# Queries, keys and values of an attention block from fp16 high and low halves in place of fp32 matmuls

## The chip, the cores and the metric

The kernel runs on one core of a Trainium2 chip (TensorE for matmuls, VectorE, ScalarE and GpSimd for elementwise work, SyncE for DMA queues). The metric is the device time of one execution in microseconds (us), lower is better. A run of the profiler shows the same program with each engine's instructions.

## What is computed

In short, a small vision block on 8 images of 512 tokens with 256 channels, and one class token each:

```python
h = einsum('bhid,oi,od->bho', x, weighted_sum, weight)      # tokens, 8 x 512 x 256
h = concatenate([broadcast(cls_tok), h], axis=1)
# attention among the 16 heads of one token, each 16 wide
z = layernorm(h)
q, k, v = (einsum('bnc,oc->bno', z, w_qkv) + b_qkv) split in 3, as (token, head, 16)
p = softmax(einsum('bnhd,bngd->bnhg', q, k) * 256 ** -0.5, axis=-1)
h = h + einsum('bnc,oc->bno', rearrange(einsum('bnhg,bngd->bnhd', p, v)), w_out) + b_out
# mixture of 8 experts, top 2, on layernorm(h)
h = h + sum over the two experts of weight * ((silu(z2 Wg + bg) * (z2 Wu + bu)) Wd + bd)
```

## The kernel before

The program has three stages, one after the other: `attend_stage` (tokens, attention, output projection, routing, and the splitting of the experts' weights), `expert_stage` (40 tiles of 256 routed rows) and `combine_stage`. The change is in the first alone.

`attend_stage` keeps all of h in SBUF as 33 row tiles of 128 rows: tile 32 (`CLS`) is the class token, the others are worked in pairs. `pair_of(g)` gives the tiles of group g: the class tile for g = 0, then two tiles each, 17 groups. A loop over steps i = -1 to 18 is written out by hand on each engine, in that engine's own order, and semaphores tie the orders together. In step i the engines work at once on

- tokens of the pair of group i + 2 (`tokens`, L776, eight accumulated fp32 matmuls for each tile), its mean and variance (`layer_stats`, L929), GpSimd's root (`root`, L489) and the norm (`layer_norm`, L940, tile z1),
- queries, keys and values of group i + 1: z1 is transposed (`transpose_z1`, L688), copied from PSUM by ScalarE (`copy_z1t`, L572), multiplied (`queries`, `keys`, `make_v`, L751 to L774), and the queries and keys are split in fp16 halves by ScalarE (`high`, L581) and VectorE (`low`, L947), stacked by DMAs and put in order by VectorE (`reorder`, L1072),
- attention of group i in `NB` = 8 bursts of four blocks: `logits` (L701, fp16, to one of two PSUM banks), the row maxima on VectorE (`largest`, L953), the maxima turned and sent back as two more rows (`turn_max`, `split_max`, `store_max`), then `keyed` (L721), the exponential on ScalarE (`exponent`, L592) and `values` (L737, fp32),
- output projection and residual of earlier tiles (`project`, `residual`), the second norm, and for an odd step from 5 on the routing of one image (`router_exp`, `route`, `weights_of`, `ranking`, `slots_of`, `scatter`),
- the experts' weights: in an even step VectorE takes the largest value (`weight_size`) and GpSimd reduces it over the partitions (`weight_max`, L518), in an odd step VectorE makes scales of it (`weight_scale`), ScalarE the high half (`split_high`, L617) and VectorE the low half (`split_low`, L1093).

"Step i" below is this i; "even" and "odd" go by it. TensorE's order in a full step is: transposes of the first tile, burst 0, transposes of the second, burst 1, then the four groups of queries and keys (c = 0, 1 of each) with bursts 2 to 5 between them, tokens with bursts 6 and 7, `turn_max`, values' first tile, the rest of the tokens, then `keyed` and `values` of the eight bursts by turns, with values' second tile behind the second `keyed`. A burst of logits from the third on waits until VectorE has reduced the burst two before it (L709). The third `values` waits for the third exponential (L742).

In short, ScalarE's order at the end of a full step, and VectorE's in the middle of one:

```python
# ScalarE, L654                        # VectorE, L1165
for n in ahead[1:2]:                   layer_stats, copy_v(0), layer_norm of ahead[0]
    copy_h(n)                          row_low, copy_rl, route
for b, x in enumerate(todo):           weight_size (even) or split_low (odd)
    exponent(i, x)                     weights_of
    if b in (3, 5): copy_attt          layer_stats, layer_norm of ahead[1]; copy_v(1)
```

`wqk` (queries and keys) and `wv` hold the weights in fp32. In the setup VectorE takes the largest query and key weight and bias (L1108), GpSimd reduces them over the partitions (L526), and VectorE scales the weights by powers of two in eight instructions (L1126) and copies those of the values (L1113).

Of the kernel before, what the change touches and what calls it, by code (L numbers as in the profile page):

```python
# [206 lines left out]
def attend_stage(nc, banks, kept, x_t, cls, tok_w, tok_ws, w_qkv, b_qkv, w_o, b_o, w_router, w_gu, h, att_dram,  # L207
# [9 lines left out]
    with ExitStack() as ctx:  # L217
# [8 lines left out]
        wqk = sb("wqk", [P, KC, 2, 2, P])  # L226
        wv = sb("wv", [P, KC, C])
# [11 lines left out]
        mags = sb("mags", [P, 2, 3, 2])  # L239
        qk_scale = sb("qk_scale", [P, 4, 2])  # L240
# [6 lines left out]
        z1t = sb("z1t", [P, KC, 2 * P])  # L247
# [66 lines left out]
        stats_done, eps_added, rstd_done, z1_done = sem("stats_done"), sem("eps_added"), sem("rstd_done"), sem("z1_done")  # L314
        z1t_done, z1t_copied = sem("z1t_done"), sem("z1t_copied")
# [172 lines left out]
        def _(pool):  # L488
# [33 lines left out]
            pool.memset(half[:, :], -0.5).then_inc(filled, 1)  # L522
            pool.memset(qs1[:, :, :], 0.0).then_inc(staged, 1)
# [16 lines left out]
            pool.tensor_copy(id16[:, :], id32[:, :]).then_inc(cast, 1)  # L540
# [17 lines left out]
        def _(act):  # L558
# [12 lines left out]

            def copy_z1t(g, tau):  # L572
# [3 lines left out]
                src = Z1T_BANK[:, 0:KC * P].rearrange("p (c m) -> p c m", c=KC)  # L576
# [46 lines left out]
            act.wait_ge(masks_stored, 16 * 4)  # L623
            for i in range(-1, LAST + 2):
# [15 lines left out]
                for n in ahead[0:1]:  # L640
                    copy_h(n)
                for g in routed_in(i):
                    router_exp(g)
                if not full:
                    for n in ahead[1:2]:
                        copy_h(n)
                    for n in atts:
                        copy_attt(n)
# [4 lines left out]
                else:  # L653
                    for n in ahead[1:2]:  # L654
                        copy_h(n)
                    for b, x in enumerate(todo):
                        exponent(i, x)
                        if b in (3, 5):
                            for n in atts[b // 2 - 1:b // 2]:
                                copy_attt(n)  # L660
# [4 lines left out]
        def _(pe):  # L665
# [22 lines left out]
            def transpose_z1(n):  # L688
                u = nth(n)
                pe.wait_ge(z1_done, u + 1)  # L690
# [60 lines left out]
            def queries(g, c):  # L751
# [3 lines left out]
                for k in range(KC):  # L755
                    last = pe.matmul(QV_BANK[:, c * 2 * P:(c + 1) * 2 * P], wqk[:, k, 0, c, :], z1t[:, k, :], start=k == 0, stop=k == KC - 1)
# [3 lines left out]
            def keys(g, c, y_before, rl_before):  # L760
# [3 lines left out]
                for k in range(KC):  # L764
                    last = pe.matmul(KY_BANK[:, c * 2 * P:(c + 1) * 2 * P], wqk[:, k, 1, c, :], z1t[:, k, :], start=k == 0, stop=k == KC - 1)
# [3 lines left out]
            def make_v(g, v):  # L769
                pe.wait_ge(q_split, 2 * g + 2)  # L770
                wait(pe, v_copied, 2 * g + v)
                for k in range(KC):
                    last = pe.matmul(QV_BANK[:, v * C:(v + 1) * C], z1t[:, k, v * P:(v + 1) * P], wv[:, k, :], start=k == 0, stop=k == KC - 1)
# [51 lines left out]
            pe.wait_ge(consts, 16)  # L825
            pe.wait_ge(qk_ready, 1)
# [99 lines left out]
        def _(dve):  # L926
# [13 lines left out]
            def layer_norm(n):  # L940
# [3 lines left out]
                wait(dve, z1t_done, u - 1)  # L944
                dve.tensor_scalar(z1[:, s, :], h[:, n, :], mv[:, s, 0:1], rstd[:, s, 1:2], ALU.subtract, ALU.mult).then_inc(z1_done, 1)

# [22 lines left out]
            def copy_v(g, v):  # L969
                dve.wait_ge(v_done, 2 * g + v + 1)  # L970
                wait(dve, v_stored, 16 * 2 * g)
                dve.tensor_tensor(vs[:, v, :], QV_BANK[:, v * C:(v + 1) * C], bv[:, :], ALU.add).then_inc(v_copied, 1)
# [135 lines left out]
            for k in range(KC):  # L1108
                dve.tensor_reduce(mags[:, 0, k, :], raw[:, k, 0:2 * C].rearrange("p (t c) -> p t c", t=2), AX.X, ALU.max,
                                  apply_absolute_value=True).then_inc(mags_done, 1)  # L1110
            dve.tensor_reduce(mags[:, 0, 2, :], bqk[:, :, :], AX.X, ALU.max, apply_absolute_value=True).then_inc(mags_done, 1)
            for k in range(KC):
                dve.tensor_copy(wv[:, k, :].rearrange("p (g d) -> p g d", g=NH), raw[:, k, 2 * C:].rearrange("p (d g) -> p g d", g=NH))  # L1113
# [6 lines left out]
            chain.link(dve.tensor_scalar(inv, size, 2.0 / QS, 2.0 ** -9, ALU.mult, ALU.max))  # L1120
# [416 lines left out]
```

## Time and profile before

| | |
|---|---|
| median of 3 runs | 1123.7 us (1119.75 to 1124.67) |
| the profiled execution | 1124.17 us, with a span of 1121.9 us |
| TensorE, matmuls | 952.1 us busy (85% of the span) |
| TensorE, weight loads | 761.4 us (68%) |
| VectorE | 536.7 us (48%) |
| ScalarE | 371.3 us (33%) |
| GpSimd | 229.1 us (20%) |
| mean granted clock of TensorE | 0.897 of full speed |

The span is that of the recorded instructions; the execution's own time is 2.3 us longer. Busy time of TensorE is modelled and includes the tail of each matmul, so neighbouring matmuls overlap in it; the distance between two starts says what one costs. An fp32 matmul of the program stands as two MATMUL records. "Idle before ... <- X" tells what ended an engine's idle time. The attention stage fills the span up to some 700 us.

### The profile page before, as it was taken

Reading aid. Unit: us, or ns where it says so; the run is one execution under the profiler, and the core shown is the slowest. Engines: PE = TensorE matmul, PEld = TensorE weight load, DVE = VectorE, ACT = ScalarE, POOL = GpSimd, SP = SyncE. Lnnn points to the kernel's source line nnn. Section 1 sums busy time; section 2 is a strip of 40 time slices with the busy share of each in tenths; the row PEclk is TensorE's granted clock in tenths of the full one; section 3 lists DMA queues with packets and bytes.
Section 4 is the critical chain, followed back from the end, with each engine's and each line's share of the span. In section 5 each row is a group of like instructions: output and inputs, shape, how many; then the busy total and the mean of one; then the engine's idle time right before and its main releaser. Section 6 shows DMA issues by size and latency. Waiting matters only on the chain. (4 is left out here: it accounts for less than half of the span.)

```text
span 1121.9 us, 20839 instructions
## 1 busy us (share of the span) xinstructions
PE 952.1 (85%) x6430; PEld 761.4 (68%) x6431; DVE 536.7 (48%) x1285; ACT 371.3 (33%) x695; POOL 229.1 (20%) x303
## 2 busy tenths in 40 slices
PE   1789999998999999999889730999999999999920
PEld 1657777776777767767667420788888888888820
DVE  4366766675757657657571322233333333333316
ACT  0113333333333333333432111344444444444410
POOL 2000011041410413204131133122222222222210
PEclk9879999899998989989885555899999999999975
DMA  5435453363633635335230114862111111111029
GB/s 162 136 95 161 102 173 66 83 198 91 202 75 80 197 90 178 78 97 160 53 104 20 48 38 159 324 223 66 58 59 50 56 48 53 56 56 58 19 83 367
DMA packets 143542, 123.97 MB, mean 111 GB/s; under 512 B 82968, under 2 KB 118079, under 8 KB 140272
## 3 DMA queue, kind: packets, MB, share of 16 engines
q1 hardware_dynamic: 132256, 101.97, 31.1%
q0 software_dynamic: 6976, 16.89, 4.3%
q10 hardware_dynamic: 4240, 4.20, 1.1%
q8 instruction: 41, 0.67, 0.2%
q14 instruction: 29, 0.24, 0.1%
HBM read 68.72 MB, written 42.58 MB: 99 GB/s over the span
## 5 line engine op out<-in xcount | busy, mean ns | idle before, releaser
L1376 DVE SCALAR_TENSOR_TENSOR hid<-bank,bu,sg 128x256 f32<-128x256 f32 x160 | 77.4, 484 | 218.3 <-ACT sg L1334 218.3
L1398 PE MATMUL bank<-zt,gu 128*128 128x256 f16 x640 | 175.8, 275 | 3.2 <-DMA down<-in_w_down 3.2
L1399 PE MATMUL bank<-zt,gu 128*128 128x256 f16 x640 | 175.7, 275 | 0.0
L1400 PE MATMUL bank<-zt,gu 128*128 128x256 f16 x640 | 175.6, 274 | 0.0
L1409 PE MATMUL bank<-down,hid 128*128 x640 | 159.9, 383 | 0.0
L1334 ACT ACTIVATE sg<-bank,bg,inv_scale 128x256 f32<-128x256 f32 x160 | 90.3, 564 | 179.4 <-PE bank L1400 151.1
L748 PE MATMUL bank<-vb,prob 128*128 128x96 f32 x1026 | 147.5, 292 | 1.0 <-ACT prob L596 1.0
L1313 POOL DMA_INDIRECT expert_out<-yw,zg x80 | 78.8, 985 | 310.2 <-ACT yw L1342 298.0
L748 PEld LDWEIGHTS bank<-vb,prob 128*128 128x128 f32 x1026 | 131.7, 201 | 12.2 <-issue 2.5
L783 PE MATMUL bank<-wtok,xs 128*128 128x256 f32 x512 | 137.2, 407 | 0.0
L596 ACT ACTIVATE prob<-bank,att_scale 128x512 f32<-128x512 f32 (+1 forms) x129 | 86.6, 684 | 107.2 <-PE bank L732 107.2
L1409 PEld LDWEIGHTS bank<-down,hid 128*128 128x128 f32 x640 | 112.2, 190 | 11.4
L958 DVE TENSOR_REDUCE nmx<-bank 128x4 f32<-128x512 f32 (+1 forms) x129 | 86.6, 684 | 46.5 <-PE bank L713 46.2
L783 PEld LDWEIGHTS bank<-wtok,xs 128*128 128x128 f32 x512 | 97.1, 202 | 15.6 <-issue 1.4
L713 PE MATMUL bank<-kst,qst 56*128 56x128 f16 x513 | 55.1, 233 | 28.8 <-DVE nmx L958 19.2
L713 PEld LDWEIGHTS bank<-kst,qst 56*128 56x128 f16 x513 | 31.1, 99 | 69.8 <-DVE nmx L958 38.8
L513 POOL DMA_INDIRECT routed<-zx,slot x66 | 66.0, 1000 | 42.5 <-ACT zx L609 23.2
L1399 PEld LDWEIGHTS bank<-zt,gu 128*128 x640 | 63.1, 99 | 15.3
L1398 PEld LDWEIGHTS bank<-zt,gu 128*128 x640 | 63.0, 98 | 13.7 <-issue 4.9
L1400 PEld LDWEIGHTS bank<-zt,gu 128*128 x640 | 63.1, 99 | 7.7
L1366 DVE SCALAR_TENSOR_TENSOR ye<-bank,inv_scale,bd 128x256 f32<-128x256 f32 x80 | 35.0, 479 | 62.1 <-PE bank L1409 62.1
L502 POOL TENSOR_SCALAR rstd<-mv 128x1 f32<-128x1 f32 (+1 forms) x33 | 29.4, 892 | 167.3 <-DVE mv L999 167.3
(164 smaller groups left out, 1167.3 us busy)
## 6 DMA issues: line engine op xcount, KB each, us to landing
xs<-in_x_t SPq DMA_DIRECT2D x32, 512.0 KB, 6.7
zg<-routed SPq DMA_DIRECT2D x40, 258.0 KB, 2.6
gu_in<-in_w_gu SPq DMA_DIRECT2D x8, 1024.0 KB, 7.3
gu_halves<-gu SPq DMA_DIRECT2D x8, 1024.0 KB, 5.3
gu<-gu_halves SPq DMA_DIRECT2D x8, 1024.0 KB, 5.5
eo<-expert_out SPq DMA_DIRECT2D x8, 1024.0 KB, 13.8
qs<-hl SPq DMA_DIRECT2D x102, 64.0 KB
ks<-hl SPq DMA_DIRECT2D x102, 64.0 KB, 2.6
```

The source lines that it names most:

```text
L596: act.activation(prob[:, x % PR, :, :].rearrange("p j m -> p (j m)")[:, 0:cols], L_BANK[x % 2][:, 0:cols], ACT.Exp, scale=att_scale[:, :]) ...
L713: last = pe.matmul(L_BANK[x % 2][:, j * P:(j + 1) * P], qst[r, s, k % KB, :], kst[r, s, k % KB, :], start=True, stop=True)
L748: last = pe.matmul(dst, prob[:, x % PR, j, :], pair, start=True, stop=True)
L783: last = pe.matmul(H_BANK[:, 0:C], xs[:, n % XR, c * P:(c + 1) * P], wtok[:, c, :], start=c == 0, stop=c == XC - 1)
L958: dve.tensor_reduce(nmx[:, b * BLK:b * BLK + blocks], L_BANK[x % 2][:, 0:blocks * P].rearrange("p (j m) -> p j m", j=blocks), AX.X, ALU.ma ...
L1313: pool.indirect_dma_start(out=expert_out[:, :], out_offset=bass.IndirectOffsetOnAxis(ap=zg[:, s, t, ROW - 1:ROW].bitcast(U32), axis=0), in ...
L1334: act.activation(sg[:, c, :], GU_BANK[c][:, 0:TR], ACT.Silu, scale=inv_scale[:, bass.ds(e, 1)], bias=bg[:, bass.ds(e * MC + c, 1)]).then_i ...
L1376: dve.scalar_tensor_tensor(hid[:, s % 2, c, :], GU_BANK[c][:, TR:2 * TR], bu[:, bass.ds(e * MC + c, 1)], sg[:, c, :], ALU.add, ALU.mult).t ...
L1398: pe.matmul(dst, hi, z_hi, start=k == 0, stop=False)
L1399: pe.matmul(dst, hi, z_lo, start=False, stop=False)
L1400: last = pe.matmul(dst, lo, z_hi, start=False, stop=k == KC - 1)
L1409: last = pe.matmul(Y_BANK[t][:, 0:C], hid[:, s % 2, c, t * P:(t + 1) * P], down[:, bass.ds(e * (MC * C) + c * C, C)], start=c == 0, stop=c ...
```

## The change

Queries, keys and values are computed as high x high + low x high + high x low, with fp16 halves of the normalized rows and of the weights, in place of fp32 products. ScalarE makes the high half of z1 (`z1_halves`), VectorE the low half (`z1_rest`), TensorE transposes four fp16 blocks of 128 columns in place of two fp32 ones, ScalarE copies them all to `z1t`, and each accumulation group has six fp16 matmuls in place of two fp32 ones. The setup scales the weights of the values as well, puts each block of weights in order in `worder` and splits it in two. The identity in fp16 is cast earlier on GpSimd.

```diff
@@ setup of tiles
-        wqk = sb("wqk", [P, KC, 2, 2, P])
-        wv = sb("wv", [P, KC, C])
+        wqk = sb("wqk", [P, KC, 2, 2, 2, P], F16)
+        wv = sb("wv", [P, KC, 2, C], F16)
+        inv_v = sb("inv_v", [P, 1])
+        worder = sb("worder", [P, C])
-        z1t = sb("z1t", [P, KC, 2 * P])
+        z1h = sb("z1h", [P, 2, 2 * C], F16)
+        z1t = sb("z1t", [P, 2 * KC, 2 * P], F16)
@@ GpSimd
             pool.memset(half[:, :], -0.5).then_inc(filled, 1)
+            pool.wait_ge(consts, 16)
+            pool.tensor_copy(id16[:, :], id32[:, :]).then_inc(cast, 1)
@@ ScalarE
+            def z1_halves(n):
+                u = nth(n)
+                act.wait_ge(z1_done, u + 1)
+                wait(act, z1t_done, u - 1)
+                act.activation(z1h[:, u % 2, 0:C], z1[:, u % 2, :], ACT.Copy).then_inc(z1_high, 1)
...
             act.wait_ge(masks_stored, 16 * 4)
+            z1_halves(CLS)
...
                 for n in ahead[0:1]:
                     copy_h(n)
+                for n in ahead[0:1]:
+                    z1_halves(n)
...
                     for b, x in enumerate(todo):
                         exponent(i, x)
+                        if b == 1:
+                            for n in ahead[1:2]:
+                                z1_halves(n)
@@ TensorE
-                for c in range(KC):
-                    last = pe.transpose(Z1T_BANK[:, c * P:(c + 1) * P], z1[:, u % 2, c * P:(c + 1) * P], id32[:, :])
+                for c in range(2 * KC):
+                    last = pe.transpose(Z1T_BANK[:, 0:KC * P].bitcast(F16)[:, c * P:(c + 1) * P], z1h[:, u % 2, c * P:(c + 1) * P], id16[:, :])
...
-                    last = pe.matmul(QV_BANK[:, c * 2 * P:(c + 1) * 2 * P], wqk[:, k, 0, c, :], z1t[:, k, :], start=k == 0, stop=k == KC - 1)
+                    dst = QV_BANK[:, c * 2 * P:(c + 1) * 2 * P]
+                    pe.matmul(dst, wqk[:, k, 0, 0, c, :], z1t[:, k, :], start=k == 0, stop=False)
+                    pe.matmul(dst, wqk[:, k, 0, 0, c, :], z1t[:, KC + k, :], start=False, stop=False)
+                    last = pe.matmul(dst, wqk[:, k, 0, 1, c, :], z1t[:, k, :], start=False, stop=k == KC - 1)
@@ VectorE
+            def z1_rest(n):
+                u = nth(n)
+                dve.wait_ge(z1_high, u + 1)
+                dve.tensor_tensor(z1h[:, u % 2, C:2 * C], z1[:, u % 2, :], z1h[:, u % 2, 0:C], ALU.subtract).then_inc(z1_low, 1)
...
-                    for c in range(2):
-                        dve.tensor_scalar(wqk[:, k, t, c, :].rearrange("p (d h) -> p d h", d=HD),
-                                          raw[:, k, t * C:(t + 1) * C].rearrange("p (h c d) -> p c d h", c=2, d=HD)[:, c, :, :],
-                                          up[:, t:t + 1], None, ALU.mult)
+                    for c in range(2):
+                        chain.link(dve.tensor_scalar(ordered[:, c, :, :], src[:, c, :, :], up[:, t:t + 1], None, ALU.mult))
+                    full_ = worder[:, :].rearrange("p (c m) -> p c m", c=2)
+                    chain.link(dve.tensor_copy(wqk[:, k, t, 0, :, :], full_))
+                    chain.link(dve.tensor_tensor(wqk[:, k, t, 1, :, :], full_, wqk[:, k, t, 0, :, :], ALU.subtract))
...
                 for n in z2s:
                     row_low(n)
+                for n in ahead[0:1]:
+                    z1_rest(n)
...
                     reorder(i + 1, qs1, q_stacked, qst, q_ordered)
+                for n in ahead[1:2]:
+                    z1_rest(n)
```

Keys and values are changed as the queries are. `z1_rest` of a pair's first tile stands behind `row_low`, of its second behind the first `reorder`. Line numbers below in rows of the changed kernel are its own.

ScalarE in the second part of a full odd step, from the copy of the first token tile (h) on. Before:

```order
L590 ACTIVATE h<-bank 128x256
L615 ACTIVATE ex<-below 128x32
L590 ACTIVATE h<-bank 128x256
L596 ACTIVATE prob<-bank,att_scale 128x512 x4
L570 ACTIVATE attt<-bank 128x256
L596 ACTIVATE prob<-bank,att_scale 128x512 x2
```

After:

```order
L601 ACTIVATE h<-bank 128x256
L581 ACTIVATE z1h<-z 128x256
L626 ACTIVATE ex<-below 128x32
L601 ACTIVATE h<-bank 128x256
L607 ACTIVATE prob<-bank,att_scale 128x512 x2
L581 ACTIVATE z1h<-z 128x256
L607 ACTIVATE prob<-bank,att_scale 128x512 x2
L575 ACTIVATE attt<-bank 128x256
L607 ACTIVATE prob<-bank,att_scale 128x512 x2
```

The four exponentials (prob) that stood together have the second tile's high half (z1h) between the second and the third.

TensorE from burst 1 of a step (L713, then L731) over the first group of queries (L756, then L775 to L777). Before:

```order
L693 MATMUL bank<-id,z 128x128 x2
L713 MATMUL bank<-kst,qst 128x128 x4
L756 MATMUL bank<-z1t,wqk 128x256 x2
L713 MATMUL bank<-kst,qst 128x128 x4
L756 MATMUL bank<-z1t,wqk 128x256 x2
```

After:

```order
L711 MATMUL bank<-id,z1h 128x128 x4
L731 MATMUL bank<-kst,qst 128x128 x4
L775 MATMUL bank<-z1t,wqk 128x256
L776 MATMUL bank<-z1t,wqk 128x256
L777 MATMUL bank<-z1t,wqk 128x256
L775 MATMUL bank<-z1t,wqk 128x256
L776 MATMUL bank<-z1t,wqk 128x256
L777 MATMUL bank<-z1t,wqk 128x256
L731 MATMUL bank<-kst,qst 128x128 x4
```

Two fp32 matmuls between bursts have become six fp16 ones, and two transposes four.

VectorE in the setup, over the query weights. Before:

```order
L1122 SCALAR_TENSOR_TENSOR att_scale<-qk_scale 128x1
L1126 TENSOR_SCALAR wqk<-gu_in,qk_scale 128x128 x4
L1129 TENSOR_SCALAR bqk<-bqk,qk_scale 128x2
L1126 TENSOR_SCALAR wqk<-gu_in,qk_scale 128x128 x4
L1129 TENSOR_SCALAR bqk<-bqk,qk_scale 128x2
L945 TENSOR_SCALAR z<-h,mv,rstd 128x256
```

After, the query weights (each instruction behind the first scaling waits for the one ahead):

```order
L1156 SCALAR_TENSOR_TENSOR att_scale<-qk_scale 128x1
L1162 TENSOR_SCALAR worder<-gu_in,qk_scale 128x128 x2
L1164 CAST wqk<-worder 128x256
L1165 TENSOR_TENSOR wqk<-worder,wqk 128x256
L1162 TENSOR_SCALAR worder<-gu_in,qk_scale 128x128 x2
L1164 CAST wqk<-worder 128x256
L1165 TENSOR_TENSOR wqk<-worder,wqk 128x256
L1166 TENSOR_SCALAR bqk<-bqk,qk_scale 128x2
```

Each two scalings, once straight into wqk, go into worder now and are followed by a cast and a subtraction; key weights and value weights (two rounds of a scaling, a cast and a subtraction) come in the same way before the norm.

## Rows read from the trace of the kernel before

**Rows 1.** Stretches, steps 7, 8, 9, 11: length, engines' busy us, granted clock, DMA.

```profile
261.39:297.86 36.47, 32.55 (x226) 25.10 (x226) 25.21 (x75) 13.69 (x26) 5.31 (x9) 1.00 0.47 124
297.86:330.22 32.36, 31.98 (x217) 24.72 (x216) 21.06 (x40) 11.62 (x24) 12.79 (x16) 1.00 0.46 140
330.22:368.54 38.32, 35.49 (x226) 26.74 (x224) 25.22 (x75) 13.62 (x26) 5.30 (x9) 0.91 0.45 119
...
400.91:440.43 39.52, 36.90 (x226) 27.68 (x224) 25.22 (x75) 13.73 (x26) 5.31 (x9) 0.87 0.41 108
```

**Rows 2.** Timeline of TensorE, step 10: start us, us.

```profile
369.49 0.41 PE L693 MATMUL bank<-id,z 128*128 128x128 f32 x2 [0.24 <-ACT z1t L579]
...
370.37 1.13 PE L756 MATMUL bank<-z1t,wqk 128*128 128x256 f32 x4
371.43 0.39 PE L713 MATMUL bank<-kst,qst 56*128 56x128 f16 x4
371.76 1.13 PE L756 MATMUL bank<-z1t,wqk 128*128 128x256 f32 x4
...
381.02 1.03 PE L773 MATMUL bank<-wv,z1t 128*128 128x256 f32 x4
381.89 1.89 PE L783 MATMUL bank<-wtok,xs 128*128 128x256 f32 x8
```

**Rows 3.** Expert stage: TensorE's timeline, then weight loads on the page.

```profile
749.85 0.61 PE L1431 MATMUL bank<-id,zg 128*128 128x128 f16 x8
...
753.06 0.27 PE L1398 MATMUL bank<-zt,gu 128*128 128x256 f16 x1
753.17 0.27 PE L1399 MATMUL bank<-zt,gu 128*128 128x256 f16 x1
...
L1399 PEld LDWEIGHTS bank<-zt,gu 128*128 x640 | 63.1, 99 | 15.3
```

**Rows 4.** Durations: ScalarE's copies, one source line, groups, VectorE's reduction.

```profile
369.93 0.38 ACT L579 ACTIVATE z1t<-bank 128x256 f32<-128x256 f32 x1 [0.59 <-PE bank L693]
...
L1349 ACT ACTIVATE zt<-bank x40: 1024/1024/1025, 700.2 to 1063.4; 128x1024 f16<-128x1024 f16 x40
...
L604 ACT ACTIVATE zx<-z 128x256 f16<-128x256 f32 x24 | 8.7, 419 | 0.0
...
L958 DVE TENSOR_REDUCE nmx<-bank 128x4 f32<-128x512 f32 (+1 forms) x129 | 86.6, 684 | 46.5 <-PE bank L713 46.2
```

**Rows 5.** Timeline, step 9, first half: VectorE, TensorE (start us, us).

```profile
336.47 0.15 DVE L1085 TENSOR_SCALAR gmax<-gmax 128x1 uint32<-128x1 uint32 x1 [3.19 <-POOL gmax L520]
...
338.18 0.39 PE L713 MATMUL bank<-kst,qst 56*128 56x128 f16 x4 [2.22 <-DVE nmx L958]
```

**Rows 6.** Timeline, step 9, second half: VectorE, ScalarE, TensorE.

```profile
351.99 0.17 DVE L1019 COPY rl<-bank 128x16 f32<-128x16 f32 x1 [0.26 <-PE bank L808]
...
359.12 0.41 DVE L945 TENSOR_SCALAR z<-h,mv,rstd 128x256 f32<-128x256 f32 x1 [1.00 <-POOL rstd L496]
...
356.51 0.69 ACT L596 ACTIVATE prob<-bank,att_scale 128x512 f32<-128x512 f32 x1 [1.21 <-PE bank L732]
...
358.18 1.10 PE L748 MATMUL bank<-vb,prob 128*128 128x96 f32 x8
```

**Rows 7.** Timeline, steps 10 and 2: second tile's norm, third exponential or values.

```profile
388.62 0.41 DVE L945 TENSOR_SCALAR z<-h,mv,rstd 128x256 f32<-128x256 f32 x1 [0.99 <-POOL rstd L496]
...
389.24 0.69 ACT L596 ACTIVATE prob<-bank,att_scale 128x512 f32<-128x512 f32 x1 [1.21 <-PE bank L732]
...
120.66 0.41 DVE L945 TENSOR_SCALAR z<-h,mv,rstd 128x256 f32<-128x256 f32 x1 [0.99 <-POOL rstd L496]
...
119.59 1.13 PE L748 MATMUL bank<-vb,prob 128*128 128x96 f32 x8
```

**Rows 8.** Timeline of VectorE, setup.

```profile
14.44 1.03 DVE L1126 TENSOR_SCALAR wqk<-gu_in,qk_scale 128x128 f32<-128x128 f32 x4
...
20.87 0.72 DVE L945 TENSOR_SCALAR z<-h,mv,rstd 128x256 f32<-128x256 f32 x1 [4.19 <-POOL rstd L496]
```

More of the change, by code:

```diff
@@ L238, in attend_stage @@
         half = sb("half", [P, 1])
[L239 to L240 removed]
+        mags = sb("mags", [P, 2, 3, 3])
+        qk_scale = sb("qk_scale", [P, 4, 3])
         att_scale = sb("att_scale", [P, 1])
@@ L657, in _ @@
                         exponent(i, x)
+                        if b == 1:
+                            for n in ahead[1:2]:
+                                z1_halves(n)
                         if b in (3, 5):
@@ L764, in keys @@
                 for k in range(KC):
-                    last = pe.matmul(KY_BANK[:, c * 2 * P:(c + 1) * 2 * P], wqk[:, k, 1, c, :], z1t[:, k, :], start=k == 0, stop=k == KC - 1)
+                    dst = KY_BANK[:, c * 2 * P:(c + 1) * 2 * P]
+                    pe.matmul(dst, wqk[:, k, 1, 0, c, :], z1t[:, k, :], start=k == 0, stop=False)
+                    pe.matmul(dst, wqk[:, k, 1, 0, c, :], z1t[:, KC + k, :], start=False, stop=False)
+                    last = pe.matmul(dst, wqk[:, k, 1, 1, c, :], z1t[:, k, :], start=False, stop=k == KC - 1)
                 if c == 1:
@@ L772, in make_v @@
                 for k in range(KC):
-                    last = pe.matmul(QV_BANK[:, v * C:(v + 1) * C], z1t[:, k, v * P:(v + 1) * P], wv[:, k, :], start=k == 0, stop=k == KC - 1)
+                    dst, high_ = QV_BANK[:, v * C:(v + 1) * C], z1t[:, k, v * P:(v + 1) * P]
+                    pe.matmul(dst, high_, wv[:, k, 0, :], start=k == 0, stop=False)
+                    pe.matmul(dst, high_, wv[:, k, 1, :], start=False, stop=False)
+                    last = pe.matmul(dst, z1t[:, KC + k, v * P:(v + 1) * P], wv[:, k, 0, :], start=False, stop=k == KC - 1)
                 last.then_inc(v_done, 1)
@@ L825, in _ @@
             pe.wait_ge(consts, 16)
+            pe.wait_ge(cast, 1)
             pe.wait_ge(qk_ready, 1)
@@ L1124, in _ @@
                 for k in range(KC):
+                    src = raw[:, k, t * C:(t + 1) * C].rearrange("p (h c d) -> p c d h", c=2, d=HD)
+                    ordered = worder[:, :].rearrange("p (c d h) -> p c d h", c=2, d=HD)
                     for c in range(2):
[L1126 to L1130 removed]
+                        chain.link(dve.tensor_scalar(ordered[:, c, :, :], src[:, c, :, :], up[:, t:t + 1], None, ALU.mult))
+                    full_ = worder[:, :].rearrange("p (c m) -> p c m", c=2)
+                    chain.link(dve.tensor_copy(wqk[:, k, t, 0, :, :], full_))
+                    chain.link(dve.tensor_tensor(wqk[:, k, t, 1, :, :], full_, wqk[:, k, t, 0, :, :], ALU.subtract))
+                dve.tensor_scalar(bqk[:, t, :], bqk[:, t, :], up[:, t:t + 1], None, ALU.mult)
+            for k in range(KC):
+                chain.link(dve.tensor_scalar(worder[:, :].rearrange("p (g d) -> p g d", g=NH), raw[:, k, 2 * C:].rearrange("p (d g) -> p g d", g=NH),
+                                             up[:, 2:3], None, ALU.mult))
+                chain.link(dve.tensor_copy(wv[:, k, 0, :], worder[:, :]))
+                chain.link(dve.tensor_tensor(wv[:, k, 1, :], worder[:, :], wv[:, k, 0, :], ALU.subtract))
+            dve.tensor_copy(mags[:, 0, 0, 0:1], inv_v[:, :]).then_inc(qk_ready, 1)
             layer_norm(CLS)
+            z1_rest(CLS)
             dve.wait_ge(tok_in, 16 * 2)
```

23 lines of the change are left out of this document (11 added, 12 removed).

## The prediction, made before the changed kernel was run

> **What bounds the kernel now.** I read the page first, then the table of stretches by step, the timeline of one even and one odd step, and the setup. A step i of the attention stage handles 256 rows in each of several phases: a new pair's query, key and value products, the attention of the pair before, tokens and rows of others. In an even step TensorE is the bound: 31.98 us busy of 32.36, at the full granted clock [rows 1]. An odd step has the same products and takes 36.47 to 39.52 us, because it stands still once for some 2.2 us. Where the granted clock then falls (mean 0.91 and 0.87) a step costs 38.32 and 39.52; the one where it stays at 1.00 costs 36.47 [rows 1]. The steps call for different sums.
>
> **The products themselves.** One accumulation group of queries or keys is two fp32 matmuls, four records in the trace. Between two fp16 bursts of logits it takes 371.43 - 370.37 = 1.06 us, and the burst behind it, which is followed by fp32 again, 0.33 [rows 2]. After the change it is six fp16 matmuls of 256 columns. The expert stage runs exactly these, one every 0.11 us (753.06 to 753.17) with a weight load for each [rows 3]: 0.66 us, so 0.40 less. An fp16 transpose takes 0.06 us in a row of eight (0.61 with the tail of the last) [rows 3], and by the same pitch a burst of four logits that no longer stands before fp32 takes 0.22 in place of 0.33. For the four groups of queries and keys with three such bursts that is 4 x 0.40 + 3 x 0.11 = 1.9 us. The group of values between fp32 tokens takes only 381.89 - 381.02 = 0.87 now [rows 2] and would take 0.66 and two changes of type at about 0.1: nothing. The one between logits and fp32 values gains 0.3 with its burst; both together 0.25.
>
> Against that: fp16 transposes write 512 halves per row tile, where ScalarE now copies 256 words in 0.38. Its fp16 copy of 1024 took 1.024 [rows 4], so 512 take about 0.60 on the line between the two. Two such copies lie open on the path, since the second transposes wait for the first copy (idle 0.24) and the queries for the second [rows 2]: 0.43, and 0.15 for the change of type ahead, 0.6 in all. An even step nets 1.9 - 0.6 + 0.25 = 1.55, and VectorE does not yet stop it: the seventh burst needs the fifth reduction, which ends after five of 0.69 [rows 4] and four operations of 256 columns at 0.42, 5.1 us, while TensorE by the sums above comes to that burst 6.8 us after the first.
>
> At this point a rule speaks against the change. The rows show a 99 ns weight load for each of these matmuls, and starts that are still 0.11 apart [rows 3]; so the load lies under the matmul before. The Trainium skill (TensorE: Matmul & The Clock Gate, Part 3, on what overlaps) says that a weight load overlaps matmuls in flight only when it goes to another row group; all of these use the full array. By that rule the six matmuls would cost their loads as well, and it is the last rival below. The trace disagrees with it here.
>
> **An odd step's first half is not TensorE's.** At the end of an even step GpSimd turns to an all-reduce of the largest expert weight. VectorE has its result only at 336.47, after 3.19 us of idle, makes scales, and only then reduces the third burst; the fifth burst starts at 338.18 after 2.22 us of idle [rows 5]. This chain hangs on the previous step's end, not on queries. Whatever the products save ahead of 338.18 becomes more idle, about 3.1 us in place of 2.2. I take 0 for this half. The seventh burst hangs on the same chain, through ScalarE's high half of expert weights, then the high and low halves of the queries, so the last key group's gain is swallowed too.
>
> **The new wait in the second half.** This is the term that decides. The change puts the fp16 high half of the second row tile's normalized rows (z1_halves) in ScalarE's fixed order behind the second exponential of the step. ScalarE takes what follows only afterwards. In odd steps from the fifth on, VectorE's order puts routing, the low half of the expert weights and the router's weights ahead of that tile's norm. In step 9 the norm starts at 359.12 and ends at 359.53, but the third exponential runs at 356.51, and TensorE takes its values at 358.18 [rows 6]. After the change: the norm ends about 0.2 later, since the first tile's low half (0.42) goes in ahead of the read of router logits at 351.99, which had 0.26 of idle before it; then 0.42 for the high half, by the like copy [rows 4], and 0.69 for the exponential. The values start at about 360.95 in place of 358.18. They would otherwise start 0.3 earlier, so TensorE idles 3.1 us and the step loses 2.8. From there to the end of step 9 TensorE has no slack, and nothing gives it back. Steps 5, 7, 9, 11 and 13 are alike: 5 x 2.8 = **+14.0**. Step 15 has no tile ahead: 0.
>
> In an even step the norm ends at 389.03 and the third exponential is at 389.24 [rows 7]. The high half pushes it to about 389.65, and 0.15 to 0.2 of it reaches TensorE. Even steps 4 to 14: 6 x -1.4 = **-8.4**.
>
> Step 2 has the split of the output bias on VectorE, and its norm starts only at 120.66, where TensorE took the values at 119.59 [rows 7]. The same count gives about 3.8 of idle against 1.6 gained: **+2.3**. There VectorE also waits for ScalarE's high half before the first low half, 0.5, as it does in steps 1 and 3. Step 3: 1.6 gained, 0.8 back: **-0.8**. Step 1 runs half its first part at the low clock, where the groups gain twice as much: 2.5 gained, 0.9 back, **-1.6**.
>
> **The clock after the new idle.** Idle of 2.2 us was followed by the low clock in most odd steps, and a step with it cost 38.32 - 36.47 = 1.85 to 39.52 - 36.47 = 3.05 more [rows 1]. The new idle is longer and ahead of dense work. I take 2.5 for each: six places (steps 2, 5, 7, 9, 11, 13), **+15.0**. In step 7, which keeps the full clock now, the first idle grows from 2.2 to 3.1 and should lose it too: **+2.3**. Bounds for a place: 0, as in step 7, and 3.05, as in step 11.
>
> **Setup.** Eight scalings of query and key weights take VectorE 1.03 us for each four; the class tile's norm comes after 4.19 us of idle, when GpSimd has its root [rows 8]. The change makes of it a chain with a wait behind each instruction: eight quarters at 0.36, four casts at about 0.34, four subtractions at 0.46, and two rounds for values, 8.5 us in place of 2.1; with wider maxima and scales 1.0 more. The cover is 4.2, so the norm is 3.5 later. On the same path follow the high half, the low half and two longer copies, 1.4 less 0.3 of transposes. The first queries start 4.6 later. The first two rounds of queries and keys run mostly at the low clock and give back 1.6. Together **+3.0** (1 to 5); the cast of the identity goes ahead of two of GpSimd's memsets, which are long done when the queries start, and costs nothing.
>
> **Sum.** 3.0 - 1.6 + 2.3 - 0.8 - 8.4 + 14.0 + 15.0 + 2.3 = 25.8. The profiled execution took 1124.2 us, 0.5 over the median of the three runs; 1124.2 + 25.8 = **1150.0 us**. The expert stage and the tail keep their instructions: 0.
>
> **Rivals.**
> 1. *The wait does not bite*: ScalarE's high half does not hold the exponentials, because the norm comes earlier than I count or values have slack. Then no place stands still: odd steps give 0.3 each, even ones, with 2 and 3, 1.55 to 1.65, step 1 2.5, and step 7 keeps its longer first idle: 3.0 - 2.5 - 3.2 - 9.3 - 1.5 + 2.3 = -11.2, 1113.0 us, **faster**. It decides if the high half is done by about 356.5 in step 9; the rows put its input 3.0 later. For it is only that TensorE's idle is not yet to be seen anywhere there. 0.12.
> 2. *Idle without a loss of clock*: the new idle comes in full, but dense work right before and behind it keeps the clock, as step 7 kept it after 2.24 us: 25.8 - 17.3 = 8.5, 1132.7 us, slower. Against it stand the other odd steps. 0.13.
> 3. *VectorE becomes the bound in even steps*: 5.1 us, with the halves of the queries that VectorE must first get from ScalarE, against 6.8 is not much slack. The gain of 8.4 would be lost: 1158 us. 0.03.
> 4. *Weight loads are not hidden* behind another load's matmul: each fp16 product then costs 0.11 + 0.10, a group 1.26 in place of 1.06 instead of 0.66; 3.6 us worse in each of nine steps and 1.2 in five: 1188 us. The skill's rule on row groups named above says this. The rows of the expert stage exclude it almost wholly. 0.01.
>
> **How the numbers follow.** My forecast has 0.71. A measurement here tells about 0.5% (5.6 us) from no change. Slower by more than that are the forecast, rivals 2, 3 and 4, less the lower end of rival 2: 0.84. Faster is rival 1 with its better part, 0.12; within 0.5% 0.04. The range 1129 to 1162 takes rival 2 with a little more gain at its low end, and the upper clock bound (seven places at 3.05, +4.1) with a late setup and less gained in even steps at its high end; it leaves rival 1 outside.
>
> **What would show it.** In the profile after: six matmuls 0.11 apart for a group, even steps near 31.0 us; in steps 5 to 13 about 3 us of idle ahead of the third burst of values, released by ScalarE's exponential, with ScalarE waiting on VectorE's norm; a low granted clock twice in each of those steps; 3.1 us idle ahead of the fifth burst of logits. Wrong would be odd steps below 36.5 us, or a second half without idle.

## The result, and the profile after

The changed kernel takes **1201.6 us** (median of 4 runs, 1194.6 to 1206.5), the kernel before 1124.2 beside it (4 runs, 1119.8 to 1129.7): a ratio of 1.068, 95% interval 1.061 to 1.075. The forecast was 1150.0, range 1129 to 1162. The sign came as forecast, and by the mechanism that was forecast (a new wait of TensorE, and a low clock after it), but the loss is three times as large.

The profiled execution has a span of 1200.0 us, 78.1 more than before, at a mean granted clock of 0.836. The page's second part shows where:

```profile
PE   0679898898998998998989873099999999999930
...
PEclk9889899789688699597785555599999999999975
```

A digit is 30 us. PEclk falls to 6, 6 and 5 on the way, although PE itself is at 9 in all three places. Then it stands at 5 (1.2 GHz, half of 2.4) for five digits, where PE goes from 9 down to 0; the page before has four such digits too. The same stretches as in [rows 1], steps 7, 8, 9 and 11, with step 10 between the last two, in the changed kernel (length, busy us of PE, PEld, DVE, ACT, POOL, granted clock, DMA):

```profile
282.26:329.38 47.12, 40.93 (x242) 31.18 (x240) 26.12 (x77) 14.77 (x28) 6.17 (x10) 0.77 0.47 140
329.38:365.51 36.13, 35.73 (x233) 26.09 (x232) 21.97 (x42) 12.76 (x26) 11.94 (x16) 0.83 0.26 67
365.51:415.55 50.04, 43.88 (x241) 33.00 (x240) 26.15 (x77) 14.80 (x28) 6.17 (x10) 0.71 0.44 132
415.55:449.79 34.24, 33.85 (x233) 25.23 (x232) 21.96 (x42) 12.76 (x26) 11.94 (x16) 0.88 0.27 72
449.79:496.63 46.84, 40.92 (x241) 31.20 (x240) 26.14 (x77) 14.77 (x28) 6.16 (x10) 0.77 0.47 141
```

Odd steps took between 36.5 and 39.5 us before and take about 47 to 50 now. VectorE did not become the bound: it is busy for 26 us of 47. TensorE's own busy time rose by 8.4 us in steps 7 and 9 and by 4.0 in step 11, and that is the clock, since at full clock the new products are shorter. Four of the six even steps from 4 to 14 got longer as well; they begin in a low clock that they did not cause. Nothing of this shows in the busy shares of the page.

The new wait stands where it was forecast. TensorE, ScalarE and VectorE in step 9's second half, to be laid beside [rows 6]:

```profile
393.75 0.33 PE L849 MATMUL bank<-mask,ones 128*128 128x96 bf16 x4
396.58 2.02 PE L766 MATMUL bank<-vb,prob 128*128 128x96 f32 x8 [2.49 <-ACT prob L607]
...
395.53 0.42 ACT L581 ACTIVATE z1h<-z 128x256 f16<-128x256 f32 x1 [4.31 <-DVE z L973]
395.86 1.25 ACT L607 ACTIVATE prob<-bank,att_scale 128x512 f32<-128x512 f32 x2
...
395.09 0.41 DVE L973 TENSOR_SCALAR z<-h,mv,rstd 128x256 f32<-128x256 f32 x1 [1.00 <-POOL rstd L500]
```

Read from the bottom: the norm of the second tile at 395.09, the high half at 395.53 after ScalarE had stood 4.31 us waiting for it, the exponential behind, the values released by it after 2.49 us. Steps 5, 7, 11 and 13 show 2.49 to 2.52 as well. What follows the wait is the news (windows of the same steps, same columns):

```profile
394.00:396.58 2.58, 0.09 (x3) 0.00 (x1) 1.58 (x4) 1.05 (x3) 0.79 (x2) 0.98 0.00 0
396.58:400.00 3.42, 3.42 (x16) 2.89 (x17) 1.60 (x2) 1.31 (x3) 0.00 (x0) 0.50 0.34 38
...
410.00:415.55 5.55, 5.55 (x24) 4.53 (x23) 1.81 (x8) 1.72 (x3) 1.64 (x3) 0.50 0.00 0
415.55:420.00 4.45, 4.06 (x27) 2.47 (x25) 2.71 (x6) 1.19 (x2) 3.23 (x5) 0.50 0.25 91
420.00:423.00 3.00, 3.00 (x18) 1.74 (x16) 1.48 (x3) 0.84 (x2) 2.39 (x3) 0.50 0.32 117
423.00:427.00 4.00, 4.00 (x28) 2.59 (x27) 2.54 (x5) 1.45 (x4) 1.45 (x2) 0.90 0.51 160
```

From 396.58 on the granted clock is 0.50, to the end of step 9 and some 8 us into step 10: 27 us. TensorE is busy in all of the first 19. A burst of values takes 2.02 in place of 1.10 [rows 6]. The low stretches behind the new wait in steps 5, 7, 9, 11 and 13 (same columns):

```profile
232.64:249.71 17.07, 16.66 (x68) 12.77 (x68) 7.16 (x15) 4.86 (x9) 2.87 (x4) 0.50 0.61 208
311.15:341.87 30.72, 30.32 (x138) 21.29 (x138) 12.89 (x28) 8.15 (x17) 11.21 (x12) 0.50 0.49 165
396.50:423.78 27.28, 26.81 (x123) 19.65 (x124) 12.02 (x26) 7.19 (x14) 10.26 (x11) 0.50 0.46 160
478.40:509.12 30.72, 30.33 (x138) 21.30 (x138) 12.90 (x28) 8.15 (x17) 11.20 (x12) 0.50 0.48 165
563.74:587.63 23.89, 23.50 (x108) 16.98 (x106) 10.02 (x25) 6.34 (x12) 10.11 (x11) 0.50 0.38 133
```

They last 17 to 31 us, and TensorE is busy in all but 0.4 to 0.5 us of each.

### The profile page after: what moved, and what is told of

Read it like the earlier page. It is cut to its first block and busy times, and to the rows that moved or that the text cites. A ratio compares the mean times of both kernels' runs of the same rounds, so it can differ in the third digit from the quotient of the medians.

```text
span 1200.0 us, 21492 instructions
## 1 busy us (share of the span) xinstructions
PE 997.6 (83%) x6700; PEld 790.3 (66%) x6701; DVE 559.1 (47%) x1334; ACT 389.5 (32%) x728; POOL 231.5 (19%) x303
## 5 line engine op out<-in xcount | busy, mean ns | idle before, releaser
L766 PE MATMUL bank<-vb,prob 128*128 128x96 f32 x1026 | 182.4, 338 | 18.8 <-ACT prob L607 18.8
L766 PEld LDWEIGHTS bank<-vb,prob 128*128 128x128 f32 x1026 | 161.4, 242 | 34.7 <-ACT prob L607 16.2
L731 PE MATMUL bank<-kst,qst 56*128 56x128 f16 x513 | 60.8, 251 | 29.5 <-DVE nmx L991 20.1
L731 PEld LDWEIGHTS bank<-kst,qst 56*128 56x128 f16 x513 | 34.5, 107 | 65.1 <-DVE nmx L991 32.6
L1445 PEld LDWEIGHTS bank<-zt,gu 128*128 x640 | 62.9, 98 | 13.7 <-issue 5.0
```

The source lines that it names most:

```text
L731: last = pe.matmul(L_BANK[x % 2][:, j * P:(j + 1) * P], qst[r, s, k % KB, :], kst[r, s, k % KB, :], start=True, stop=True)
L766: last = pe.matmul(dst, prob[:, x % PR, j, :], pair, start=True, stop=True)
L1445: pe.matmul(dst, hi, z_hi, start=k == 0, stop=False)
```

## The experiments

Two theories at first. **A**: the wait is the cause, most of its price is the low clock after it, and each removed wait gives that back. **B**: the extra fp16 work itself (products, halves, ScalarE's and VectorE's passes) slows the steps. Ratios are to the kernel before, run on the same chip beside each, with 95% intervals. Experiments ran on several chips, so between runs the ratios compare better than the times. Rows and step lengths are from one profiled execution of each kernel.

**e1: the pass over the second tile later.** In ScalarE's order:

```diff
-                        if b == 1:
+                        if b == 3:
                             for n in ahead[1:2]:
                                 z1_halves(n)
```
(after the copy that b == 3 has too.)

> The second tile's high half stands behind the fourth exponential and the copy of attended rows, not behind the second; nothing else differs from the changed kernel. Theory A (the new wait in ScalarE's order makes TensorE idle 2.5 us in steps 5 to 13 and the low clock that follows lasts through the bursts of values): the idle and the second low-clock stretch go, odd steps come back to 36.5 to 40 us, even steps keep 31.3, the setup keeps its 8.4 us: 1118 to 1132 us in all. Theory B (the low clock comes from the fp16 products themselves, which do less for the clock than the fp32 ones): the idle goes (12 us), the low clock stays: 1175 to 1190 us.

1135.2 us, ratio 1.013 (1.005 to 1.021), 3 us above A's range. The wait is gone from steps 5 to 13; odd steps took 35.6 to 38.7 us, even ones 31.3 to 31.8. The work is the same, so B falls. What is left of the loss lies in the setup, in step 2 (36.92 us against 28.17 before, with 1.5 us of idle still there) and in step 15. Steps 5 and 6:

```profile
203.52:240.70 37.18, 33.74 (x241) 25.56 (x241) 25.91 (x77) 14.75 (x28) 5.30 (x9) 0.91 0.44 120
240.70:272.04 31.34, 30.53 (x233) 23.66 (x233) 21.88 (x42) 12.70 (x26) 12.90 (x16) 1.00 0.47 146
```

**e2: the wait alone.** The kernel before, fp32 products, with one more ScalarE instruction at the same place (and, not shown, VectorE waits for it two tiles later, before it writes these rows again):

```diff
+            def read_z1(n):
+                act.wait_ge(z1_done, u + 1)
+                act.activation(z1x[:, :], z1[:, u % 2, :], ACT.Copy).then_inc(z1_read, 1)
...
                     for b, x in enumerate(todo):
                         exponent(i, x)
+                        if b == 1:
+                            for n in ahead[1:2]:
+                                read_z1(n)
```

> The kernel before, with fp32 products, and one more ScalarE operation: a copy of the second tile's normalized rows to a spare tile, at the place where the change puts the high half. It computes nothing that is used. Theory A: the wait alone does it, 1170 to 1195 us, with TensorE at the low clock from the third burst of values to the end of steps 5 to 13. Theory B: only the idle is added, about 5 x 2.8 and 1 to 3 us in step 2, 1138 to 1145 us.

1204.5 us, ratio 1.074 (1.067 to 1.082), above A's range of 1170 to 1195: a copy of one row tile that nothing uses costs 84 us, as much as the whole change. TensorE waits 2.14 to 2.28 us for it in each of the five steps. Steps 9 and 10:

```profile
365.44:415.99 50.55, 45.44 (x226) 34.23 (x225) 25.42 (x75) 14.05 (x27) 6.16 (x10) 0.71 0.44 131
415.99:453.02 37.03, 37.00 (x216) 27.48 (x216) 21.23 (x40) 11.92 (x25) 12.06 (x16) 0.85 0.27 66
```

**e3: the wait filled.** The changed kernel, the values no earlier than before, but TensorE at work meanwhile (steps 5 to 13):

```diff
+                            if i in (5, 7, 9, 11, 13):
+                                pe.wait_ge(h_copied, min(2 * (i + 2), NT - 1))
+                                for _ in range(46):
+                                    pe.matmul(PV_BANK[1][:, 3 * P:4 * P], kst[:, i % 2, 0, :], qst[:, i % 2, 0, :], start=True, stop=True)
                         values(i, b, todo[b])
```

> The changed kernel with its wait, but TensorE fills the time ahead of the third burst of values in steps 5 to 13 with 46 fp16 matmuls of 128 columns whose results nobody reads (2.6 us at full clock, against 2.5 of idle). Theory A, that idle is what takes the clock: these steps keep the full clock in their second half and come to 39 to 42 us, 1145 to 1165 us in all, although the values start no earlier. If the clock falls all the same (it is the wait as such, or the bursts themselves): 1195 to 1210 us.

1149.3 us, ratio 1.025 (1.018 to 1.033), as expected from A: 52 below the changed kernel, with as much time lost at the place. Steps 9 and 10:

```profile
344.98:385.24 40.26, 36.74 (x287) 28.35 (x286) 26.14 (x77) 14.67 (x28) 5.32 (x9) 0.92 0.47 133
385.24:416.58 31.34, 30.52 (x233) 23.67 (x233) 21.99 (x42) 12.76 (x26) 12.79 (x16) 1.00 0.40 118
```

This separates the two parts. In steps 5 to 14 the profiles give 411.3 us for the changed kernel, 357.6 for e3 and 343.9 for e1 (354.2 before). So the lost time of five waits is 13.7, 2.7 each, and the clock after them 53.7, **10.7 each**. The low clock behind the first stalls of these steps adds up to 30.7 us in each of the three profiles and so drops out. The size moves with the execution: e5 below has the changed kernel's order in these steps and takes 403.9 us, which gives some 9 each.

**e4: a shorter wait.** As e1 with b == 2, which leaves 1.01 to 1.04 us of idle in steps 5 to 13, one burst later.

> The high half stands behind the third exponential, so that the fourth waits for it: an idle of 0.5 to 1.3 us ahead of the fourth burst of values in steps 5 to 13 in place of 2.5 ahead of the third. Theory A with loss in proportion to idle: about a third of the changed kernel's loss, 1140 to 1160 us. Theory A with a fall that needs a longer idle: no second low-clock stretch, 1123 to 1138 us.

1161.1 us, ratio 1.036 (1.025 to 1.046): 1 us above the range of a loss in proportion to idle, and well above that of a fall that needs more idle. Neither fits the steps. With the same idle, steps 5, 9 and 11 took 45.0, 44.3 and 43.2 us (clock 0.78 to 0.80), steps 7 and 13 39.0 and 39.1 (0.91). So idle of 1 us before this work costs either little more than itself or some 5 us more; what decides between them stays open.

**e11: the same fillers behind the wait.** e3's 46 matmuls after the third burst of values, not ahead of it:

> The changed kernel with e3's 46 matmuls of 128 columns behind the third values burst of steps 5 to 13, so behind the idle stretch and not in it. They compute nothing that is used. Theory A (what decides is that the idle stretch is not there; once the clock is low, the bursts that follow hold it there, and a run of fp16 matmuls of full partitions like those of the next step's first half brings it back): the 2.5 us of idle stays, the fillers take 2.5 to 5 us, the granted clock returns with them or right behind, the rest of the step runs at full clock, odd steps 42 to 45 us, even ones 31.34, total 1165 to 1185. Theory B (the clock stays low for its time whatever runs): the step pays the fillers on top, odd steps 50 to 53, total 1215 to 1230.

1166.9 us, ratio 1.036 (1.028 to 1.043), as expected from A: 35 us *faster* than the changed kernel, by adding useless work. The wait stays (2.26 to 2.52). Step 9 from the wait on, and step 10:

```profile
385.73:387.50 1.77, 1.77 (x8) 1.77 (x9) 1.60 (x2) 0.53 (x1) 0.00 (x0) 0.50 0.65 74
387.54:390.00 2.46, 2.46 (x25) 2.46 (x24) 0.00 (x0) 0.00 (x0) 0.00 (x0) 0.50 0.19 50
390.00:393.00 3.00, 3.00 (x33) 2.73 (x31) 0.00 (x0) 0.43 (x2) 0.00 (x0) 0.70 1.07 363
393.00:401.58 8.58, 8.58 (x65) 6.91 (x64) 5.46 (x14) 4.01 (x7) 3.28 (x4) 1.00 0.67 258
401.58:432.92 31.34, 30.52 (x234) 23.66 (x232) 21.98 (x42) 12.77 (x26) 12.79 (x16) 1.00 0.30 78
```

The clock is back within the fillers in all five steps, 1.7 to 4.7 us after the first of them. Without them it stayed down for 17 to 31 us of keyed and values bursts, projections and transposes in the changed kernel, and for 10 to 31 in e5. That mix holds it down, though by the records TensorE hardly pauses; a run of fp16 matmuls on all 128 rows brings it back. Which trait of the mix does it was not tried.

**e5: the cast's place.** GpSimd's cast of the identity behind the two memsets again, otherwise the changed kernel.

```diff
-            pool.wait_ge(consts, 16)
-            pool.tensor_copy(id16[:, :], id32[:, :]).then_inc(cast, 1)
             pool.memset(qs1[:, :, :], 0.0).then_inc(staged, 1)
             pool.memset(ks1[:, :, :], 0.0).then_inc(staged, 1)
+            pool.wait_ge(consts, 16)
+            pool.tensor_copy(id16[:, :], id32[:, :]).then_inc(cast, 1)
```

> The changed kernel with one order on GpSimd turned round: the cast of the identity to fp16 comes after the two memsets of the setup, no longer ahead of them. Theory A (GpSimd's order made the setup longer: the memsets began late behind the wait for the identity's load, so the all-reduce of the magnitudes ran at 17.55 where it ran at 12.74 before): the all-reduce is back near 13, the first full logits burst comes near 70.5 to 71.5 us where it came at 75.2 (before: 66.8), and the total is 3.5 to 5 us below the changed kernel's 1201.6, give or take what the clock does in steps 2 and 8 to 16: 1190 to 1200. Theory B (the setup grew by VectorE's own longer splits of the weights): the burst stays within 1 us of 75.2 and the total near 1201. The 2.5 us idle stretches ahead of the third values burst stay in both.

1195.7 us, ratio 1.064 (1.057 to 1.071); the first full burst comes at 70.85, as A had it. The total's interval overlaps the changed kernel's, and steps with their clock scatter by more than the 4 us at stake; the place itself is clear. GpSimd in the changed kernel:

```profile
4.59 0.29 POOL L528 CAST id<-id 128x128 f16<-128x128 f32 x1 [3.79 <-DMA id<-in_ident]
4.83 1.81 POOL L529 MEMSET qs<- 128x2048 f16 x1
6.57 1.80 POOL L530 MEMSET ks<- 128x2048 f16 x1
17.55 0.42 POOL L532 PARTITION_ALL_REDUCE mags<-mags  x1 [9.18 <-issue]
```

and in e5:

```profile
2.47 1.80 POOL L528 MEMSET ks<- 128x2048 f16 x1
4.40 0.29 POOL L530 CAST id<-id 128x128 f16<-128x128 f32 x1
13.38 0.43 POOL L532 PARTITION_ALL_REDUCE mags<-mags  x1 [8.69 <-DVE mags L1145]
```

The all-reduce comes 8.3 to 10.1 us after GpSimd's last instruction in every profile here. In six of them (the changed kernel, e1, e3, e4, e10, e11) it waits for nothing that shows ("issue"): its operands were there at 12.98 in the changed kernel, and it came at 17.55. In the other seven VectorE's maxima ended just ahead of it (at 12.61 for 12.74 in the kernel before), so there the distance may be theirs. Late memsets pushed it from 12.74 to 17.55, and with it VectorE's scales, the norm and TensorE's first queries. These start at 33.18 against 24.60 before, and at 28.99 in e5: 4.2 of the 8.6 us are the cast's.

**e6, e7, e8: what other idle costs.** The first stall of an odd step [rows 5] is VectorE waiting for GpSimd's all-reduce of expert weights ahead of reductions that TensorE needs. Both kernels have it. e6 moves that work, in the kernel before:

```diff
-                if i >= 1 and i % 2 and (e := i // 2) < E:
-                    weight_scale(e)
                 for b, x in enumerate(todo[2:4]):
                     largest(i, b + 2, x)
...
+                if i >= 1 and i % 2 and (e := i // 2) < E:
+                    weight_scale(e)
                 if todo:
                     split_max(i)
```
and, on ScalarE, split_high(e) from behind copy_z1t to behind the first copy_h. e7 is the same in the changed kernel with e1's and e5's orders; e8 further moves the split of the value weights behind wtok's products, the bias split of step 2 to the end of that step, and puts a one-column copy ahead of ScalarE's first wait.

> The kernel before, with the expert weights' scale on VectorE moved behind the last maxima of the step and ScalarE's pass over these weights moved behind its copy of the first token tile; nothing else. Theory A (any idle stretch of TensorE near 2.2 us or more is followed by the low clock and so costs more than itself; the first stall of each odd step is VectorE's wait for GpSimd's all-reduce of the weights' maximum): the first stalls of 2.2 to 2.7 us are gone, their low clock too, odd steps come to 33 to 35.5 us from 36.5 to 39.5, seven of them: total 1090 to 1105 from 1120.3. Theory B (only the new wait's place is followed by the low clock, or the work moved holds the exponentials up in turn): odd steps stay at 36.5 or above and the total is 1112 to 1125.

> The changed kernel with three orders altered: ScalarE's pass over the second tile comes after the fourth exponential (as in e1_late), the cast comes after the memsets, and the expert weights' scale and pass are moved as in e6. Theory A: e1_late's 1135.2 less 4.5 in the setup, less 7 times 3 to 5 for the first stall and its low clock, less up to 9 in step 15, whose low clock began at that stall: 1085 to 1105, at or below e6, since the products themselves are 1.03 us per step shorter. Theory B (a step with all the work of the halves on VectorE and ScalarE is bound by them): odd steps stay at 36 or above, total 1112 or more, above e6 by over 10.

> As e7, and three more orders: the split of the value weights comes after the products of the token weights on VectorE, ScalarE's table is loaded by a one-column copy ahead of its first wait, and the bias split of step 2 comes at that step's end. Theory A (TensorE's first work waits for VectorE's last weight split and for the table load of 1.28 us, and step 2's idle of 1.5 us is the exponential behind the z1 pass, which VectorE's bias split held up): the first full burst 3.5 to 4.5 us earlier than in e7, step 2 at 29 to 32 us where e1_late had 36.9, total 5 to 12 below e7. Theory B (the setup is bound by VectorE's total work, wherever the split stands): the first full burst within 1 us of e7's.

1099.2, 1100.4 and 1085.4 us; ratios 0.976 (0.970 to 0.983), 0.977 (0.972 to 0.982), 0.965 (0.960 to 0.969). Step 9 of e6, then steps 8 and 9 of e8:

```profile
321.20:353.92 32.72, 32.34 (x225) 25.09 (x225) 25.13 (x75) 13.72 (x26) 5.30 (x9) 1.00 0.55 138
```
```profile
279.58:311.26 31.68, 30.59 (x233) 23.66 (x232) 22.07 (x42) 12.76 (x26) 12.79 (x16) 1.00 0.49 148
311.26:342.95 31.69, 30.88 (x241) 24.01 (x240) 25.82 (x77) 14.93 (x28) 5.29 (x9) 1.00 0.52 142
```

Every step 4 to 14 of e6 is at full clock. Odd steps with all of the halves on VectorE and ScalarE take 31.69 (step 5 of e8 32.27), 1.03 less than e6's 32.72: neither engine bounds them. e7 missed its "at or below e6" by 1.2 us, inside the intervals: it still had step 2 at 36.8 us (28.2 in e6) and 6 us more of setup. e8 came out 15.0 below e7, where 5 to 12 was expected: its step 2 is 27.07 (29 to 32 expected), and its first full burst came at 66.5 where e7 had 71.8. Part of this 5.3 is not the edit: VectorE's maxima, which wait for the input, began at 11.14 against 12.32 in e7, and e10 with e8's order had its burst at 70.2.

**e9, e10: step 15.** It has no tile ahead and so no token products; TensorE waits there for the stored maxima (2.34 us before, 2.97 in e8), and then:

```profile
512.60:515.50 2.90, 0.00 (x0) 0.00 (x0) 2.73 (x18) 0.23 (x1) 0.00 (x0) 0.70 0.10 23
515.50:518.00 2.50, 2.47 (x16) 1.98 (x17) 2.33 (x8) 1.26 (x2) 0.00 (x0) 0.50 0.46 118
...
560.00:575.00 15.00, 15.00 (x62) 11.39 (x60) 1.72 (x5) 3.52 (x6) 0.79 (x2) 0.50 0.00 0
575.00:600.00 25.00, 17.82 (x58) 12.22 (x58) 9.20 (x43) 4.99 (x12) 2.76 (x8) 0.50 0.17 54
```

(e8: half clock from 513.8 on, through the rest of step 15 and all of step 16, to 667.4, behind the start of the expert stage.) e9 is e6, e10 is e8, each with 50 matmuls of constants ahead of keyed(15, 0).

> As e6 (the kernel before, expert weights moved), and 50 matmuls of constants, 128 columns in bf16 each, ahead of the first keyed burst of step 15, where TensorE waits for the stored maxima; they compute nothing that is used. Theory A (the idle stretch costs by what follows it: after it the clock stays at 0.50 through steps 15 and 16): the fillers take 2.7 us in place of the wait of 1.6 to 2.4, and step 15 comes to 34 to 37 us from 41.4, step 16 is shorter by up to 8: total 1083 to 1095 from 1099. Theory B (the clock falls in these two steps for another reason than idle time there, as there is less work in them): no change or up to 2 us longer, 1098 to 1102.

> As e8 with the same 50 matmuls ahead of the first keyed burst of step 15. Theory A: step 15 from 42.0 to 32 to 36 us, step 16 shorter by up to 8, total 1067 to 1081 from 1085.4, and 10 to 17 below e9 as e8 was 13.8 below e6. Theory B: within 3 us of 1085.

1091.5 us, ratio 0.974 (0.970 to 0.978), and 1075.5 us, ratio 0.959 (0.955 to 0.964). Step 15 went from 41.4 to 30.7 and from 42.0 to 31.4. Step 16 got no shorter: it has idle stretches of its own (TensorE busy in 7.75 of the 10 us from 530 on in e10), and from 540 on it is at 0.50 again. So e9's and e10's totals came out right by step 15 alone, with step 16's part of the expectation wrong.

That the fillers made step 15 shorter is not shown. The profile of e7, which has none, has step 15 at 31.13 us with 2.44 us of the same wait:

```profile
517.36:548.49 31.13, 26.67 (x208) 20.30 (x206) 23.36 (x69) 13.26 (x24) 3.50 (x5) 0.89 0.42 111
```

And e9 and e10 ran on another chip than e6 and e8. The times fell by 7.7 and 9.9 us, but the kernel before beside them fell by 7.2 as well; the ratios fell by 0.0025 and 0.005, and their intervals overlap.

Like with like on one chip, the fp16 halves are worth 1099.2 - 1085.4 = 13.8 and 1091.5 - 1075.5 = 16.0 us, of which 10.4 lie in steps 4 to 14 (357.8 us in e6, 347.4 in e8); e8 and e10 also have the orders of the setup and of step 2 that e6 and e9 lack.

## Why the prediction was off

| term | predicted | measured (profiles) |
|---|---|---|
| setup, to the first full burst | +3.0 | 75.20 - 66.77 = +8.4 |
| step 1, from there | -1.6 | 29.65 - 32.06 = -2.4 |
| step 2, with its clock | +4.8 | 35.30 - 28.17 = +7.1 |
| step 3 | -0.8 | 0.0 |
| even steps 4 to 14 | -8.4 | 203.3 - 194.2 = +9.1 |
| odd steps 5 to 13, wait and clock | +14.0 +12.5 +2.3 | 239.4 - 192.4 = +47.1 |
| step 15 | 0 | 46.44 - 36.84 = +9.6 |
| step 16 to the end | 0 | -0.8 |
| sum | +25.8 | +78.1 |

- **The products: right in kind, 0.4 too much per step.** The six matmuls are 0.11 apart (367.74, 367.86, 367.97 in step 9), a group with its burst takes 1.08 in place of 1.39, the z1t copy 0.60. But a burst of logits still takes 0.32 between fp16 matmuls, not 0.22, so that an even step at full clock is 31.34, -1.03 and not -1.4. Each has its own weight load of 98 ns (median), and starts still 0.11 apart keep it hidden in the changed kernel too, so rival 4 is out:

```profile
L775 PEld LDWEIGHTS bank<-z1t,wqk x68: 95/98/152, 33.1 to 617.5; 128*128 128x128 f16 x68
```

- **The first half of odd steps: right.** Idle ahead of the fifth burst is 2.61 to 3.36, forecast 3.1.
- **The new wait: right in place, cause and price.** 2.5 of idle against 3.1 forecast, and 2.7 of lost time (e3 against e1) against 2.8.
- **"The clock after the new idle", 2.5 each: this is the step that failed.** It was sized by the first stall, the only long idle of the steps in [rows 1]. Behind that stall come 256-column products, and the low clock lasts 3.4 to 10.2 us where the clock falls at all, in the kernel before and in the changed one. Behind the new one come the keyed and values bursts, and it lasts 17 to 31 us, in four of the five places into the next step. It cost 10.7 each by e3 against the changed kernel, where the bound that I gave was 3.05; over the five waits that is 53.7 of the 78.1. It also turned the even steps from a gain to a loss, a coupling that the sum did not have. The trace before had a row for it. Its own step 16 is at 0.50 with TensorE busy for 25.5 of 28 us, and I had sized the clock from steps 7 to 11 alone:

```profile
592.00:620.00 28.00, 25.48 (x112) 20.34 (x112) 4.08 (x12) 7.53 (x14) 1.81 (x5) 0.50 0.02 6
```

- **Rivals.** 1 (the wait does not bite) is out by the rows, 2 (idle without loss of clock) is out for the new wait, where the clock fell in all five places of the changed kernel, 3 (VectorE bounds even steps) is out: e8's are at 31.34 to 31.68.
- **"The cast ... costs nothing": wrong by 4.2 us.** I asked whether the memsets were done when the queries start, and not what GpSimd does after them. With the cast behind (e5), the first queries come 4.4 after those of before, forecast 4.6, so that part stood. (Its terms, 8.5 + 1.0 - 2.1 - 4.2, give 3.2 for the norm and not the 3.5 that I wrote.) The 1.6 that the first rounds were to give back came to 0.3: e5's first full burst is 70.85 - 66.77 = 4.1 late.
- **Step 15: not foreseen.** Its clock was low already for part of the kernel before (0.86); later profiles range from 0.59 to 0.89 with nearly the same work, so of its 9.6 us I only claim that they are clock, and not what set it.

The Trainium skill (TensorE: Matmul & The Clock Gate, Part 1, HAM oscillation) describes a kernel whose every tile starts at the low clock again, since each tile's work is short beside the wait ahead of it. The second halves of the changed kernel's odd steps start at the low clock in the same way, but with long work behind a short wait: 19 us busy behind 2.49 of idle in step 9. The same part ties the full clock to TensorE being busy. e11's rows agree for fp16 matmuls back to back; the rows from 396.58 to 415.55 above, busy throughout at 0.50, do not for the bursts.

## What to carry to other kernels

Price a new wait on TensorE by the work *behind* it: look in the trace for the same kind of work after an idle stretch, and follow the granted clock until it is back, across the step's end. Where an in-order engine serves two chains (here exponentials and the high halves), put the new instruction behind the last one that TensorE waits for soon: one line in ScalarE's order (e1) was worth some 60 us, by the ratios. When a wait can't go, useful or even useless matmuls in it or right behind it may pay: here 52 and 35 us, on a kernel that still stayed slower than the one before.

## What the hardware showed that I had not expected

- Behind idle of 2.5 us the clock was at 0.50 in all five steps, behind 1.0 us in three of five. Like idle in the first half (2.2 to 3.4 us) was followed by only 3.4 to 10.2 us of it, where it was followed by any.
- Once low, the clock stayed so for 17 to 31 us of fp32 matmuls of 96 columns and short fp16 bursts with at most 0.5 us of pauses. In steps 15 and 16 of e8, where TensorE pauses more, it stayed so for 83 us. 46 fp16 matmuls on all 128 rows brought it back within 4.7 us of the first.
- In six profiles GpSimd's first all-reduce had its operands and still came only 8.3 to 10.1 us after its last instruction. An instruction that runs late ahead of it delays it: memsets that ended 4.1 us later than before went with an all-reduce 4.8 later. The Trainium skill (GPSIMD Engine Reference, 2.1 Instruction dispatch) puts some 6 us on code that is loaded at a first call, without an instruction in the profile; the rows show a gap of that kind, longer here.
